# Four attention and mixture layers on eight cores: zero products and quarters in the prologue, small GpSimd steps, stacking in lots, and sign clearing on VectorE

**Profile.** One profiled execution on the slowest core, in us unless ns is written; L12 is line 12 of the kernel. 1 busy time (PEld: TensorE's weight loads), 2 busy tenths in 40 slices (PEclk: granted clock), 3 DMA queues, 4 the chain that ended last, 5 costly groups with the idle time before them and its releaser, 6 DMA issues.

```text
span 545.3 us, 9577 instructions; the slowest of 8 cores (533.4 to 545.3 us)
## 1 busy us (share of the span) xinstructions
PE 485.8 (89%) x3776; PEld 421.9 (77%) x3776; DVE 283.0 (52%) x666; ACT 216.1 (40%) x567; POOL 63.1 (12%) x49
## 2 busy tenths in 40 slices
PE   2989999979999997888899968988999999998596
PEld 2978777669999876666899866767999998776343
DVE  2747776267343468764712567744612223687322
ACT  3510474332122247872323146654111221586220
POOL 0310000032000048302400000003400000000000
PEclk9969999999999998998799977999999999999779
DMA  6640200693479960000249999200445999951720
GB/s 168 196 136 1 98 1 2 242 339 119 161 233 116 147 251 1 1 2 2 77 159 148 114 264 382 100 1 1 154 155 189 197 118 318 323 233 22 288 78 16
DMA packets 18184, 75.70 MB, mean 139 GB/s; under 512 B 3892, under 2 KB 11297, under 8 KB 12892
## 3 DMA queue, kind: packets, MB, share of 16 engines
q1 hardware_dynamic: 18140, 75.08, 50.5%
HBM read 66.00 MB, written 0.20 MB: 121 GB/s over the span
## 4 chain that ended last, share of the span: by engine, by line
PE 74%; DVE 8%; ACT 7%; DMA 6%; issue 3%; SPq 2%; DVEq 0%
PE ring L582 37%; PE wide L885 15%; PE ring L597 9%; DMA keys<-weights 5%; PE wide L720 4%; PE wide L739 2%; PE wide L746 2%; ACT weights L1104 2%; PE ring L687 2%; SPq L494 2%; PE ring L979 1%; DMA first_matrices<-in_wk 1%; DVE negmax L1379 1%; DVE queries_or_hidden L1387 1%; ACT scores_kept L1089 1%
## 5 line engine op out<-in xcount | busy, mean ns | idle before, releaser
L597 PE MATMUL ring<-ident,weights 100*121 100x100 f32 x384 | 67.5, 293 | 13.1 <-ACT weights L1104 11.6
L597 PEld LDWEIGHTS ring<-ident,weights 100*121 100x121 f32 x384 | 54.4, 196 | 22.5 <-ACT weights L1104 18.1
L582 PE MATMUL ring<-xnT,first_matrices 128*128 128x200 f32 x352 | 67.3, 353 | 1.5 <-ACT xnT L1051 0.9
L582 PEld LDWEIGHTS ring<-xnT,first_matrices 128*128 128x128 f32 x352 | 65.0, 204 | 2.2 <-ACT xnT L1051 1.4
L1379 DVE TENSOR_REDUCE negmax<-ring 100x1 f32<-100x361 f32 x96 | 49.5, 525 | 13.9 <-PE ring L582 13.6
L582 PE MATMUL ring<-xnT,expert_slots 128*128 128x200 f32 x320 | 56.1, 332 | 0.0
L1387 DVE COPY queries_or_hidden<-ring 121x300 f32<-121x300 f32 x104 | 47.6, 463 | 13.4 <-PE ring L597 12.8
L582 PEld LDWEIGHTS ring<-xnT,expert_slots 128*128 128x128 f32 x320 | 54.4, 190 | 0.0
L1674 DVE TENSOR_TENSOR queries_or_hidden<-query_parts_or_active,scores_kept 128x400 f32<-128x400 f32 x32 | 25.2, 793 | 52.9 <-ACT query_parts_or_active L1200 52.9
L1104 ACT ACTIVATE weights<-scores_kept,negmax 100x361 f32<-100x361 f32 x64 | 38.0, 594 | 28.9 <-DVE negmax L1376 28.9
L885 PE MATMUL wide<-queries_or_hidden,first_matrices 128*128 128x200 f32 x256 | 48.1, 346 | 0.9 <-DVE queries_or_hidden L1674 0.9
(11 more groups left out here) (230 smaller groups left out, 775.4 us busy)
## 6 DMA issues: line engine op xcount, KB each, us to landing
first_matrices<-in_experts SPq DMA_DIRECT2D x6, 2048.0 KB, 26.8
expert_slots<-in_experts SPq DMA_DIRECT2D x6, 2048.0 KB, 21.1
keys<-weights SPq DMA_DIRECT2D x48, 180.5 KB, 16.3
first_matrices<-in_experts SPq DMA_DIRECT2D x4, 1536.0 KB, 7.0
expert_slots<-in_experts SPq DMA_DIRECT2D x4, 1536.0 KB, 9.9
first_matrices<-in_experts SPq DMA_DIRECT2D x5, 1024.0 KB, 5.1
expert_slots<-in_experts SPq DMA_DIRECT2D x4, 1024.0 KB, 13.3
matrices<-in_matrices SPq DMA_DIRECT2D x3, 1280.0 KB, 16.8
```

What stands on the lines that cost most here:

```text
L582: op = pe.matmul(o, l, r, start=first, stop=last)
L597: op = pe.transpose(o, i, ident[0:rows, 0:rows])
```

**Old kernel.**

| | before |
|---|---|
| time, median of 3 runs | 543.95 us (540.49 to 559.81) |
| profiled execution, its own time | 547.16 us |
| its span on the slowest core (core 3) | 545.3 us |
| spans of the eight cores | 533.4 to 545.3 us |
| TensorE busy | 485.8 us, 89% |
| VectorE busy | 283.0 us, 52% |
| ScalarE busy | 216.1 us, 40% |
| GpSimd busy | 63.1 us, 12% |
| chain that ended last | TensorE 74%, VectorE 8%, ScalarE 7%, DMA 6% |

**Computes.**

```python
# x (16,100,256), image = ctx (16,361,256), 16 heads
# layer 1 (L = 0)
q = layernorm(x) @ Wq;  k, v = split(image @ Wkv, 2)      # 64 dims a head
# layer 2 (L = 1)
scores = abs(einsum('bhsd,bhtd->bhst', qh, kh) / sqrt(16))
attn = softmax(scores)
# layer 3 (L = 2)
qp = rmsnorm(rope(x @ wq_w + wq_b));  kp = rmsnorm(rope(k @ wk_w + wk_b))
attn = softmax(einsum('bhqd,bhkd->bhqk', qp, kp) * 16 ** -0.5)
# every layer
x = x + tanh(g_xattn[L]) * attention(layernorm(x), ctx)
x = x + tanh(g_ffn[L]) * mixture(layernorm(x))
```

**Change tried.**

- A zero tile is set by VectorE, and TensorE multiplies it 17 times (128x128 by 128x512, bf16) before it waits for the first split.
- The key weights of layer 1 are loaded and split in quarters of 256 columns, not in halves; TensorE waits per quarter.
- GpSimd waits for layer 1's xn before it splits the value weights.
- GpSimd's steps on layer 3's keys are made one tile of 256 columns at a time.
- The 16 stacking DMAs of layer 3's keys are issued in three lots, after experts 1, 2 and 3 of layer 2, not all after expert 3. Other layers keep one lot.
- In layer 2, VectorE clears the sign bits of every fourth head with a bitwise AND right behind its maximum; ScalarE does the other 24.

```diff
+def signs_cleared_by(L, hh):
+    return None if L != 1 else "dve" if hh % 4 == 3 else "act"
...
-    for n in range(2):
-        load(f"ctx_{n}", M.ctxT[:, :, n, :], A["ctxT"][:, :, n, :])
-        load(f"wk_{n}", M.w0["wk"][:, :, n * 512:(n + 1) * 512], A["wk0"][n])
+    for b in range(NB):
+        load(f"ctx_{b}", M.ctxT[:, :, b, :], A["ctxT"][:, :, b, :])
+        for n in (2 * b, 2 * b + 1):
+            load(f"wk_{n}", M.w0["wk"][:, :, n * 256:(n + 1) * 256], A["wk0"][n])
...
+            if L == 1 and e in (1, 2):
+                sp.wait_ge(M.k_parts.sem, M.k_parts.at(str(L + 1)))
+                stack_keys(e - 1, 4)
             if e == 3:
 
                 sp.wait_ge(M.k_parts.sem, M.k_parts.at(str(L + 1)))
-                stack_keys()
+                for part in (0, 1) if L != 1 else (1,):
+                    stack_keys(part, 2)
...
+    pe.wait_ge(M.still_set, 1)
+    for _ in range(BUSY_LOADING):                       # 17
+        pe.matmul(M.wide[:, 1, :], M.still[:, 0:128], M.still[:, :], start=True, stop=True)
     for half in range(2):
         for b in range(NB):
             pe.wait_ge(M.ctx_split["low"].sem, M.ctx_split["low"].at(b))
-            pe.wait_ge(M.wk_split["low"].sem, M.wk_split["low"].at(half))
             for m in range(4 * half, 4 * half + 4):
+                pe.wait_ge(M.wk_split["low"].sem, M.wk_split["low"].at(m // 2))
...
     def absolute(hh):
 
+        if signs_cleared_by(1, hh) != "act":
+            return
         act.wait_ge(M.max_ready.sem, M.max_ready.at((1, hh)))
...
+            if signs_cleared_by(L, hh) == "dve":
+                if hh >= 4:
+
+                    dve.wait_ge(M.exp_ready.sem, M.exp_ready.at((1, hh - 4)))
+                dve.tensor_scalar(M.masked[:, hh % 4, :].bitcast(I32), source.bitcast(I32), 0x7FFFFFFF, None, ALU.bitwise_and)\
+                    .then_inc(done.sem, done.one(name))
...
-        for b in range(NB):
-            t = slice(b * KT, (b + 1) * KT)
-            pool.tensor_tensor(M.rot_c[:, t, :], M.rot[:, t, :], M.cos, ALU.mult)
...
+        for t in tiles:                                 # 6 tiles
+            pool.tensor_tensor(M.rot_c[:, t, :], M.rot[:, t, :], M.cos[:, t % KT, :], ALU.mult)
             for n in range(2):
+                op = pool.tensor_tensor(half(M.rot_s[:, t, :], n), half(M.rot[:, t, :], 1 - n), half(M.sin[:, t % KT, :], n), ALU.mult)
         then(op)
-        pool.tensor_tensor(M.rot, M.rot_c, M.rot_s, ALU.add).then_inc(M.k_rotated.sem, M.k_rotated.one("sum"))
+        for t in tiles:
+            op = pool.tensor_tensor(M.rot[:, t, :], M.rot_c[:, t, :], M.rot_s[:, t, :], ALU.add)
+        op.then_inc(M.k_rotated.sem, M.k_rotated.one("sum"))
...
+    pool.wait_ge(M.xn_ready.sem, M.xn_ready.at(("a0", NB - 1)))
     for n in range(2):
         pool.wait_ge(M.loaded[f"wv_{n}"], 16)
```

More of the change, by code:

```diff
@@ L50 @@
 TURNED = 5
-BUSY_PHASE, BUSY_FIRST, BUSY_HEAD = 20, 16, 2
+BUSY_PHASE, BUSY_FIRST, BUSY_HEAD, BUSY_LOADING = 20, 16, 2, 17
 PARTS = 3
@@ L156, in unit_order @@
     for L in range(LAYERS):
-        score = [(f"s{L}.{hh}", "dve" if L == 0 else "act") for hh in range(HEADS_ALL)]
+        score = [(f"s{L}.{hh}", "dve" if L == 0 or signs_cleared_by(L, hh) == "dve" else "act") for hh in range(HEADS_ALL)]
         U += score[:ahead_of(L)] + ([(f"v0.{t}.{n}", "dve") for t, n in LAST_VALUES] if L == 0 else [])
@@ L308, in place @@
     M.ident16 = sb("ident16", [128, 128], BF16)
+    M.still = sb("still", [128, 512], BF16)
     M.negmax = sb("negmax", [S, HEADS_ALL])
@@ L366, in place @@
     M.logs_ready = steps("logs_ready", norms[:5] + ["keys"] + norms[5:9] + ["queries0", "queries1"] + norms[9:])
-    M.ctx_split, M.wk_split = [{n: steps(f"{what}_{n}", range(2)) for n in ("high", "low")} for what in ("ctx", "wk")]
+    M.ctx_split, M.wk_split = [{n: steps(f"{what}_{n}", range(parts)) for n in ("high", "low")} for what, parts in (("ctx", 2), ("wk", 4))]
+    M.still_set = sem("still_set")
     M.wv_split = steps("wv_split", range(2))
@@ L406, in place @@
     M.small_loaded = {n: sem(f"{n}_loaded") for n in M.small}
-    M.loaded = {n: sem(f"{n}_loaded") for n in ("ctx_0", "ctx_1", "x", "wk_0", "wk_1", "wq", "wv_0", "wv_1", "wo", "cos",
+    M.loaded = {n: sem(f"{n}_loaded") for n in ("ctx_0", "ctx_1", "x", "wk_0", "wk_1", "wk_2", "wk_3", "wq", "wv_0", "wv_1", "wo", "cos",
                                                 "sin", "matrices_1", "matrices_2", "matrices_3")}
@@ L488, in load_expert, with stack_keys @@
         sp.dma_start(M.slot[n][:, 0:expert_width(L)], A[f"experts{L}"][e]).then_inc(M.slot_loaded[n], 16)
-    def stack_keys():
-        for s in range(STACK):
+    def stack_keys(part, parts):
+        for s in range(part * STACK // parts, (part + 1) * STACK // parts):
             for m in range(KD):
@@ L1101, in exponentials @@
         if L == 1:
-            act.wait_ge(done.sem, done.at(name))
+            cleared = M.emptied[signs_cleared_by(1, hh)]
+            act.wait_ge(cleared.sem, cleared.at(name))
             source = M.masked[:, hh % 4, :]
@@ L1276, in high_keys @@
                 first_high(name, M.kT0[:, m, b * CE:(b + 1) * CE], bank(M, name)[:, 0:CE])
[L1278 to L1285, removed]
+    for b in range(NB):
+        act.wait_ge(M.loaded[f"ctx_{b}"], 16)
+        act.activation(M.ctx_high[:, :, b, :], M.ctxT[:, :, b, :], ACT.Copy)\
+            .then_inc(M.ctx_split["high"].sem, M.ctx_split["high"].one(b))
+        for n in (2 * b, 2 * b + 1):
+            act.wait_ge(M.loaded[f"wk_{n}"], 16)
+            cols = slice(n * 256, (n + 1) * 256)
+            act.activation(M.w_high["wk"][:, :, cols], M.w0["wk"][:, :, cols], ACT.Copy)\
+                .then_inc(M.wk_split["high"].sem, M.wk_split["high"].one(n))
     high_keys(0)
@@ L1748, in vector_program @@
     dve.memset(M.eps[:, 1:2], 16 * RMS_EPS).then_inc(M.eps_set, 1)
+    dve.memset(M.still[:, :], 0.0).then_inc(M.still_set, 1)
     def low_keys(half):
@@ L1757, in low_keys @@
                     .then_inc(done.sem, done.one(name))
[L1760 to L1767, removed]
+    for b in range(NB):
+        dve.wait_ge(M.ctx_split["high"].sem, M.ctx_split["high"].at(b))
+        dve.tensor_tensor(M.ctx_low[:, :, b, :], M.ctxT[:, :, b, :], M.ctx_high[:, :, b, :].bitcast(F32), ALU.subtract)\
+            .then_inc(M.ctx_split["low"].sem, M.ctx_split["low"].one(b))
+        for n in (2 * b, 2 * b + 1):
+            dve.wait_ge(M.wk_split["high"].sem, M.wk_split["high"].at(n))
+            cols = slice(n * 256, (n + 1) * 256)
+            dve.tensor_tensor(M.w_low["wk"][:, :, cols], M.w0["wk"][:, :, cols], M.w_high["wk"][:, :, cols].bitcast(F32), ALU.subtract)\
+                .then_inc(M.wk_split["low"].sem, M.wk_split["low"].one(n))
     low_keys(0)
@@ L1848, in rotate_keys, with half @@
         pool.wait_ge(M.loaded["sin"], 16)
-        for b in range(NB):
-            t = slice(b * KT, (b + 1) * KT)
-            pool.tensor_tensor(M.rot_c[:, t, :], M.rot[:, t, :], M.cos, ALU.mult)
-            def half(buf, n):
-                return buf.rearrange("p t (m a w) -> p (t m) a w", m=KD, a=2)[:, :, n, :]
+        tiles = range(NB * KT)
+        def half(buf, n):
+            return buf.rearrange("p (m a w) -> p m a w", m=KD, a=2)[:, :, n, :]
+        for t in tiles:
+            pool.tensor_tensor(M.rot_c[:, t, :], M.rot[:, t, :], M.cos[:, t % KT, :], ALU.mult)
@@ L1856, in rotate_keys @@
             for n in range(2):
-                op = pool.tensor_tensor(half(M.rot_s[:, t, :], n), half(M.rot[:, t, :], 1 - n),
-                                        half(M.sin, n), ALU.mult)
+                op = pool.tensor_tensor(half(M.rot_s[:, t, :], n), half(M.rot[:, t, :], 1 - n), half(M.sin[:, t % KT, :], n), ALU.mult)
         then(op)
-        pool.tensor_tensor(M.rot, M.rot_c, M.rot_s, ALU.add).then_inc(M.k_rotated.sem, M.k_rotated.one("sum"))
+        for t in tiles:
+            op = pool.tensor_tensor(M.rot[:, t, :], M.rot_c[:, t, :], M.rot_s[:, t, :], ALU.add)
@@ L1861, in rotate_keys @@
+        op.then_inc(M.k_rotated.sem, M.k_rotated.one("sum"))
         pool.wait_ge(M.k_rotated.sem, M.k_rotated.at("sum"))
[L1862 to L1867, removed]
+        for t in tiles:
+            op = pool.tensor_tensor(M.squares[:, t, :], M.rot[:, t, :], M.rot[:, t, :], ALU.mult)
@@ new lines, in rotate_keys, with dims @@
+        then(op)
+        def dims(t):
+            return M.squares[:, t, :].rearrange("p (m d h) -> p m d h", m=KD, d=16)
+        for w in (8, 4):
+            for t in tiles:
+                op = pool.tensor_tensor(dims(t)[:, :, 0:w, :], dims(t)[:, :, 0:w, :], dims(t)[:, :, w:2 * w, :], ALU.add)
+            then(op)
+        every = M.squares.rearrange("p t (m d h) -> p (t m) d h", m=KD, d=16)
+        then(pool.tensor_tensor(every[:, :, 0:2, :], every[:, :, 0:2, :], every[:, :, 2:4, :], ALU.add))
@@ L1868, in rotate_keys @@
```

(3 more changed lines are left out.)

**Forecast.** TensorE, carrying 74% of the chain that ended last, was taken as the bound; 543.95 - 7.5 (prologue) + 1 (small loads) - 2 (second layer) - 0.5 (stacking) gave 535 us, 528 to 541 in 8 of 10 cases.

**Effect.** Run time went up by 0.94%.

The kernel became slower, by a little under 1%. It took 548.84 us (median of 5 runs, 546.97 to 567.22) against 542.89 us of the kernel before in the same runs: a ratio of 1.0094 with a 95% interval of 1.0067 to 1.0121. The profiled execution took 549.18 us, with spans of 537.6 to 547.4 us by core.

What follows compares the result with a forecast made beforehand.

Steps and rivals of the forecast that it cites:

- Stacking in lots: Layer 3's key stacking: products filling the time hide most of it, only 0.60 us of wait is left; -0.5 us.
- Prologue: Up to the queries: VectorE frees banks some 6 us earlier, queries start near 27 instead of 34.50 us; -7.5 us.
- GpSimd's split of the value weights under VectorE's xn steps: Prologue: two xn steps take 3.50 us during the split; putting it behind xn frees banks some 6 us earlier.
- the zero products: Prologue: they bring TensorE's fast pace from the start, 2 us more.
- the quarters: Prologue, layer 1's key weights: quarters should bring data 1.5 us earlier.
- the landing of the query weights: Prologue: the 1 MB query weights land at 26 to 27 us, so the queries start near 27 us.
- Layer 2's attention: Second layer: -2 us for small GpSimd steps and 0 us for moving sign clears to VectorE.
- small GpSimd steps: Second layer: long GpSimd steps stretch a VectorE step from 0.69 to 2.20 us and TensorE waits; small ones -2 us.
- the sign clearing: Second layer: eight clears move about 0.35 us each off ScalarE, put about 0.42 us each on VectorE; 0 us.
- The forecast's other terms: All but stacking: -7.5 us prologue, +1 us small loads, -2 us second layer's small GpSimd steps.
- +1: Values: the small loads, issued until 33.3 us, may take 1 us back.
- The stated way to a slower kernel: VectorE limits layer 2, clears delay maxima, values wait for split and late small loads; 546 us; slower: 0.03.

**Why the prediction was wrong.**

The forecast was 535 us, a gain of 9 us; measured was a loss of about 5 us (ratio 1.0094). The main cause is one part of the change, the stacking of layer 3's keys in three lots. Four of its DMAs were put ahead of the load of expert 6 of layer 2 and eight ahead of that of expert 7, and a lot now follows right behind each of the loads of experts 5 and 6. On the slowest core TensorE then waited 6.0 and 4.6 us for the loads of experts 6 and 7, and lost 4.7 us more by running slowly behind the waits (4.87 and 5.60 us instead of 2.87 for 16 products, at a granted clock of 0.5 to 0.6). Layer 2's mixture grew from 71.4 to 84.3 us in the median of the cores. With the lots put back into one and all else of the change kept, the kernel took 536.51 us (ratio 0.9828 to the kernel before); with the lots alone added to the kernel before, 554.62 us (ratio 1.0178).

- **Stacking in lots: this step failed.** The forecast counted only the 0.60 us that TensorE waited for stacked keys, and took moving the stacking earlier as free. It asked when the stacked keys would be ready and not what the DMAs push back. In the kernel before, 16 such DMAs already kept the DMA engines full at 113 GB/s for 26 us and more; with a load of 1 MB that TensorE needs about 12 us after its issue, that has a price. The 0.60 us was moreover a wait of one core of eight.
- **The room, and both sides of a load.** With only the first four stacking DMAs early the load of expert 6 landed in 11.1 to 12.6 us, TensorE waited at most 1.1 us for any expert, and the kernel took 537.56 us. In the whole change the same four stand ahead of that load, but the next four follow right behind it, and it landed in 13.0 to 18.8 us; expert 7's, with eight ahead, in 18.4 to 25.2 us. Expert 5's load had none ahead and four right behind, and took 8.2 to 12.4 us, against 5.9 to 7.5 with all the stacking in one lot behind expert 7's. So the order in the queue is not all: a load is held up by what was issued shortly before it and by what is issued right behind it. How the DMA engines divide their time was not tried.
- **Prologue: right in kind, mis-sized in its parts.** The forecast was 7.5 us less until the queries, read from the slowest core. The queries start 3.7 us earlier in the median and 5.6 us from slowest core to slowest core.
  - GpSimd's split of the value weights under VectorE's xn steps was a full collision on two cores of eight; they started their queries at 34.5 us, the others at 28.6 to 31.3 us. On the fastest core the split had ended (at 22.2 us) before the xn steps (at 24.0 us, 0.73 us). GpSimd's wait for xn takes the collision away, and for cores that have one it is the large part: without the wait (and with large GpSimd steps) the four cores where the two met started their queries at 31.8 to 35.2 us and the four others at 26.6 to 27.7 us, and the kernel took 545.59 us in a single run. With the wait, all cores of three profiled executions (one of the whole change, two with one lot) start them at 25.2 to 30.6 us.
  - The cores without a collision gained some 3 us as well, mostly by an earlier first key product (7.7 us against 10.2 in the median, 2.5 us where 1.5 was forecast). With the zero products left out it comes as early (6.9 to 8.4 us), so the quarters are the likely cause; they were not tried alone.
  - The zero products were sized at 2 us of pace, and are worth 0.2 us at the queries in the median and 0.7 us on the fastest core.
  - The forecast had the landing of the query weights, at 26 to 27 us, set the start of the queries. It did not: they landed at 18.7 to 25.8 us, and the queries started 1.8 to 7.0 us later, released by ScalarE's copy of the turned xn. On four cores TensorE was busy with products until the last 0.7 us, without a wait over 0.3 us; on the other four VectorE had waited 2.0 to 2.7 us for the masks' DMA, and TensorE 1.4 to 2.1 us for a bank. That the start came near the forecast 27 us (26.4 in the median, 28.9 on the slowest core) was in part luck.
  - Of the Trainium skill, "GPSIMD Engine Reference", section "1. Specifications", says that GpSimd shares its SBUF interfaces with VectorE and contends with VectorE's instructions in a 2-port performance mode or with two SBUF inputs. The trace agrees for a step with two inputs: 100x2 elements took 0.80 us beside GpSimd and 0.16 us away from it. The two xn steps (3.50 us beside it, 0.73 us away) are slowed too; of which kind they are the rows don't show.
- **Layer 2's attention: right in direction, too small, and for another reason.** The forecast was -2 us for small GpSimd steps, because TensorE waits for a stretched VectorE step, and 0 for the sign clearing; measured were -3.5 us together (50.0 to 46.4). The wait for the stretched step was only 0.8 us. What changed with it was the clock: before, TensorE ran at half the clock for some 7 us (0.51 at 213 to 220 us of the slowest core, with the long step at 211.8 to 214.0 us), an estimated 3.5 us; after, at 1.00 on seven of eight cores. With the signs back on ScalarE the stage takes 47.4 us (46.7 on the two cores at full clock), with large GpSimd steps 49.3 to 50.0 us at a clock of 0.93 and 53.0 us at 0.84. So small steps give about 2.5 us and the sign clearing about 1 us, both in large part by the clock, although the clearing costs VectorE 0.52 us a head and not the 0.42 forecast. Why the clock fell stays open: on the slowest core it fell inside the long step, after TensorE had idled 1.74 us for ScalarE, but on one other core it fell some 5 us ahead of the long step.
- **Without the lots the total comes out near, in part by luck.** The forecast's other terms are -8.5 us; the kernel with one lot measured -9.5 us (536.51 against 546.05 us beside it; 7 to 12 us by the interval). But by stages, in the median of the cores of the whole change, the start of layer 2's scores moved by 3.1 us, where -7.5 and +1 were forecast, and the attention by 3.5, where 2 were: one term was too large and the other too small. The stated way to a slower kernel named VectorE and late small loads; it was neither.

**What to carry to other kernels.**

Before moving a transfer earlier, list what stands behind it in the queue and how much room each of those has between issue and need; a background transfer may go ahead of a load only if its own DMA time fits into that room, and one issued right behind a load takes from the same room. A small wait on the last step of a chain does not mean that starting that chain sooner is free. When a slowed step is priced, read the granted clock behind it too, not only the wait. And compare all cores before sizing a gain: a wait on the slowest core may be a collision that the others don't have.

**What the runs showed of the hardware.**

- Stacking, which copies from one place of the core's SBUF to another in pieces of 1,444 bytes (180.5 KB over 128 partitions), moves 113 to 120 GB/s with the DMA engines full (share 1.09 to 1.10); with expert weights from HBM among them the engines moved 331 GB/s at a share of 0.96. The Trainium skill, "DMA: Bandwidth & Descriptors", section "Why small descriptors are slow (HBM only)", says that SBUF to SBUF transfers don't suffer the penalty that it describes for small descriptors. Here such copies ran at about a third of the rate with loads; the measurement decides for this kernel. Whether it comes from the size of the pieces or from the 16 partitions that each DMA writes was not tried.
- At 276 to 278 us of the slowest core 0.66 MB moved (331 GB/s for 2 us, more than stacking reaches), when the loads of experts 6 and 7 were both under way; yet expert 6 was there only at 287.22 us. Which engine or queue held the rest stays open.
- A VectorE step on 100x2 elements took 2.24 us, and 0.16 us elsewhere, when GpSimd's steps ran beside it: the price of the meeting did not go by the size of the step.
- The two waits of TensorE of 6.0 and 4.6 us on the slowest core were each followed by a stretch at a granted clock near 0.5, which cost 2.0 and 2.7 us more. A shorter wait stands ahead of a low clock too: in layer 2's attention of the kernel before, TensorE idled 1.74 us up to 210.8 us, and the granted clock was 0.51 at 213 to 220 us; whether the one brought the other was not tried. The Trainium skill, "TensorE: Matmul & The Clock Gate", section "Part 1: The HAM clock gate", says that the gate follows how busy TensorE has been; the rows agree (granted 1.00 at 276 to 278 us, 0.57 from 284 us on, around and behind the first wait).
